# Rotating the queries in the PSUM bank of their projection, with the sine product on POOL

### What is the reference?

```python
q = (x @ wq).reshape(B, S, 32, 128); k = (x @ wk).reshape(B, S, 8, 128); v = (x @ wv).reshape(B, S, 8, 128)
q, k = _rope(q, pos), _rope(k, pos)      # [t1 cos - t2 sin, t1 sin + t2 cos]
scores = einsum('bqhgd,bshd->bhgqs', qg, k) * sm_scale
allowed = (j <= i) & (j > i - 128)
out = einsum('bhgqs,bshd->bqhgd', softmax(where(allowed, scores, min)), v).reshape(B, S, 4096)
x = x + out @ wo                         # of the normalised x
x = x + base(x) + lora_experts(x)        # of the normalised x
```

### What was edited?

The cosine product, the sum and both halves of the split work in the bank of the projection; `rope_cos` goes, and `lora_rows` takes its place for the later adapter rows and for a copy of the first 128 query columns, which feed a matmul from SBUF. The product with the sine moves from VectorE to POOL, behind the slot's normalisation and ahead of its weight remainders. The bank is released by `q_lo` in place of the cosine product.

```diff
             def project_head(s):
-                wait(pe, q_taken, s - 1)
+                wait(pe, q_lo_ready, s - 1)
...
             def transpose_y(b):
                 pe.wait_ge(y_normed, b + 1)
                 if b < 2:
-                    pe.wait_ge(q_taken, SLOTS)
+                    pe.wait_ge(q_lo_ready, SLOTS)
...
             def q_split(s):                                   # ScalarE
                 act.wait_ge(q_added, s + 1)
                 wait(act, scores_done, 2 * s)
-                copy(q_hi[:, :], rope_cos[:, :]).then_inc(q_hi_ready, 1)
+                copy(q_first, pj_bank[s % 2][:, 0:P])
+                copy(q_hi[:, :], pj_bank[s % 2][:, :]).then_inc(q_hi_ready, 1)
...
+            def q_scale(s):                                   # POOL
+                pool.wait_ge(q_swapped, s + 1)
+                nc.gpsimd.tensor_tensor(rope_sin[:, :], rope_sin[:, :], sin_sb[:, :], ALU.mult).then_inc(q_scaled, 1)
...
                 if s:
                     for n in items_at(TICKS + s - 1):
                         scale_item(n)
+                if s + 1 < SLOTS:
+                    q_scale(s + 1)
                 for at in weights_at(TICKS + s):
                     weight_low(at)
...
             def q_cos(s):                                     # VectorE
                 dve.wait_ge(q_swapped, s + 1)
-                wait(dve, scores_done, 2 * s - 1)
-                TT(rope_cos[:, :], pj_bank[s % 2][:, :], cos_sb[:, :], ALU.mult).then_inc(q_taken, 1)
+                TT(pj_bank[s % 2][:, :], pj_bank[s % 2][:, :], cos_sb[:, :], ALU.mult).then_inc(q_turned, 1)
 
             def q_add(s):
-                TT(rope_sin[:, :], rope_sin[:, :], sin_sb[:, :], ALU.mult).then_inc(q_scaled, 1)
-                dve.wait_ge(q_taken, s + 1)
+                dve.wait_ge(q_turned, s + 1)
                 dve.wait_ge(q_scaled, s + 1)
-                TT(rope_cos[:, :], rope_cos[:, :], rope_sin[:, :], ALU.add).then_inc(q_added, 1)
+                TT(pj_bank[s % 2][:, :], pj_bank[s % 2][:, :], rope_sin[:, :], ALU.add).then_inc(q_added, 1)
 
             def q_low(s):
                 dve.wait_ge(q_hi_ready, s + 1)
-                TT(q_lo[:, :], rope_cos[:, :], f32(q_hi[:, :]), ALU.subtract).then_inc(q_lo_ready, 1)
+                TT(q_lo[:, :], pj_bank[s % 2][:, :], f32(q_hi[:, :]), ALU.subtract).then_inc(q_lo_ready, 1)
```

### What did one profiled run look like?

How to read it: one execution, slowest core, us unless ns; L and a number is a source line. 1 busy time by engine, 2 the same in 40 slices (tenths; PEclk the granted TensorE clock), 3 DMA queues, 4 the chain that set the end, 5 groups by cost and what they waited for, 6 DMA issues and landing times.

```text
span 727.6 us, 11242 instructions
## 1 busy us (share of the span) xinstructions
PE 705.7 (97%) x3680; PEld 595.1 (82%) x3680; DVE 512.2 (70%) x1244; ACT 476.8 (66%) x1185; POOL 257.1 (35%) x227
## 2 busy tenths in 40 slices
PE   7999999799999999999999999999999999999987
PEld 5888788588888888888888888888888888887865
DVE  5687767577777676777777777767677777798751
ACT  3565578577777777776777777767777776764310
POOL 6576445233243323332333233323333432324400
PEclk9999999899999999999999999999999999999999
DMA  8488743403030203120313031221222230100011
GB/s 276 150 275 327 265 147 126 164 30 91 16 105 30 91 15 105 30 91 16 105 31 105 26 96 57 63 69 53 69 81 91 59 120 1 30 0 1 1 44 72
DMA packets 44026, 64.12 MB, mean 88 GB/s; under 512 B 3649, under 2 KB 24385, under 8 KB 43969
## 3 DMA queue, kind: packets, MB, share of 16 engines
q1 hardware_dynamic: 43968, 63.41, 26.5%
HBM read 43.47 MB, written 19.92 MB: 87 GB/s over the span
## 4 chain that ended last, share of the span: by engine, by line
PE 87%; POOL 3%; ACT 3%; DVE 2%; DMA 2%; issue 1%; SPq 1%; ACTq 0%; DVEq 0%
PE ob L409 8%; PE pj L411 8%; PE pj L409 8%; PE pj L410 8%; PE ob L410 8%; PE ob L411 8%; PE pv L409 4%; PE pv L411 4%; PE pv L410 4%; PE tl L500 3%; POOL wo_lo L834 3%; PE sc L409 3%; PE sc L410 3%; PE sc L411 3%; PE tu L506 2%; PE sc L484 2%
## 5 line engine op out<-in xcount | busy, mean ns | idle before, releaser
L716 ACT ACTIVATE probs<-probs,row_min 128x256 f32<-128x256 f32 (+1 forms) x256 | 120.4, 471 | 88.7 <-DVE row_min L993 88.7
L866 POOL TENSOR_TENSOR probs<-probs,inv_sum 128x512 f32<-128x512 f32 x64 | 93.9, 1467 | 236.9 <-DVE inv_sum L1000 236.9
L975 DVE TENSOR_TENSOR rope_cos<-pj,cos_sb 128x512 f32<-128x512 f32 x64 | 44.3, 692 | 120.9 <-PE sc L411 88.0
L647 ACT ACTIVATE rope_sin<-pj 64x512 f32<-64x512 f32 x128 | 75.7, 591 | 46.2 <-PE pj L411 45.3
L409 PE MATMUL ob<-wo_hi,oT 128*128 128x512 f32 x256 | 101.9, 398 | 2.0 <-POOL wo_lo L834 2.0
L409 PE MATMUL pj<-xT_hi,wq_hi 128*128 128x512 f32 x256 | 100.8, 394 | 0.0
L411 PE MATMUL pj<-xT_hi,wq_lo 128*128 128x512 f32 x256 | 100.6, 393 | 0.0
L410 PE MATMUL ob<-wo_lo,oT 128*128 128x512 f32 x256 | 100.4, 392 | 0.0
L410 PE MATMUL pj<-xT_lo,wq_hi 128*128 128x512 f32 x256 | 100.4, 392 | 0.0
L411 PE MATMUL ob<-wo_hi,oT 128*128 128x512 f32 x256 | 99.7, 389 | 0.0
L993 DVE CUSTOM_DVE_ANT_0 probs<-sc,band_sb 128x256 f32<-128x256 f32 (+1 forms) x256 | 84.1, 385 | 0.0
(11 more groups left out here) (211 smaller groups left out, 1675.2 us busy)
## 6 DMA issues: line engine op xcount, KB each, us to landing
keys<-oT SPq DMA_DIRECT2D x16, 512.0 KB, 2.7
raw<-in_wq SPq DMA_DIRECT2D x32, 256.0 KB, 2.6
k_sb<-keys SPq DMA_DIRECT2D x16, 512.0 KB, 3.5
v_sb<-values SPq DMA_DIRECT2D x32, 256.0 KB, 4.1
raw<-in_wo SPq DMA_DIRECT2D x32, 256.0 KB, 2.6
values<-pT SPq DMA_DIRECT2D x11, 512.0 KB, 4.3
values<-stage SPq DMA_DIRECT2D x5, 512.0 KB, 5.0
resid<-in_x SPq DMA_DIRECT2D x8, 256.0 KB, 5.4
```

The lines of the kernel that those rows point to most:

```text
L647: return nc.scalar.activation(dst, src, ACT.Copy)
L716: last = nc.scalar.activation(e, e, ACT.Exp, bias=row_min[:, s % SMALL, i:i + 1], scale=-1.0, accum_out=row_sum[:, s % SMALL, i:i + 1])
L866: nc.gpsimd.tensor_tensor(e, e, inv, ALU.mult).then_inc(probs_b_ready, 1)
L975: TT(rope_cos[:, :], pj_bank[s % 2][:, :], cos_sb[:, :], ALU.mult).then_inc(q_taken, 1)
```

### What were the times without the change?

| | before |
|---|---|
| time, median of 3 runs | 727.71 us (725.12 to 727.85) |
| the profiled execution: its own time / its span | 729.41 us / 727.6 us |
| TensorE matmul busy | 705.7 us, 97% |
| VectorE busy | 512.2 us, 70% |
| ScalarE busy | 476.8 us, 66% |
| POOL busy | 257.1 us, 35% |
| TensorE share of the chain that ended last | 87% |
| mean granted TensorE clock | 0.991 |

### What happened to the run time?

The kernel now needs 0.82% more time.

| | before | after |
|---|---|---|
| time, median of 5 runs each | 727.35 us (725.12 to 727.85) | 732.02 us (731.14 to 734.66) |
| ratio to before, 95% interval | | 1.0082 (1.0053 to 1.0111) |
| the profiled execution: its own time / its span | 729.41 / 727.6 us | 731.62 / 729.6 us |
| TensorE / VectorE busy | 705.7 / 512.2 us | 707.7 / 473.4 us |
| ScalarE / POOL busy | 476.8 / 257.1 us | 479.2 / 307.8 us |

What follows compares the result with a forecast made beforehand. The prediction took TensorE to bound the kernel where the change acts, with POOL's order deciding. Its terms, 4.5 + 0.6 + 0.8 - 0.5 = 5.4 us, gave 733.1 us, between 730.0 and 735.5.

Steps and rivals of the forecast that it cites:

- VectorE's relief is worth nothing on its own: Between 250 and 400 us: taking 0.69 us of VectorE out of each of 64 slots shortens nothing by itself.
- Seven times 0.64 us from the order on POOL: Sixth slot of each later head group: two output-weight remainders start 0.64 us later behind the sine product; 4.5 us in all.
- 0.6 us more at the early pair of output weights, through a store: Pair at 127.98 us: the same delay leads through weight loads and a store to another stall, 0.6 us more.
- 0.8 us more at the end, since the first transpose of the normalised result waits for the last q_lo: Near 649.54 us: that transpose and 0.9 us of probability transposes come behind q_lo, itself about 0.5 us earlier; 0.8 us more.
- 0.5 us less at the first head, where the product on VectorE took 1.68 us: First head: gains about 0.5 us, as the product on VectorE took 1.68 us beside POOL.
- the way to an unchanged time: Stalls between 60 and 145 us shrink by 6 us, absorbing the remainders' delay: 727 us; chance of the same time 0.23.

### Why was the prediction right on the main cause and wrong on smaller terms?

The main cause of the loss is the place of the product with the sine in POOL's order of work. POOL runs it ahead of the remainders of two output weights, and in the sixth slot of each later group of heads, seven times in the kernel, TensorE stands waiting for just these. With the product alone moved to POOL, and the rotation left in SBUF, the kernel took 731.87 us against 726.22. With the whole change but the weight remainders ahead of the product it took 727.23, and with the rotation in the PSUM bank but the product left on VectorE 726.62, both not to be told from the kernel before. A second product in the same place lengthened five of the seven slots by another 1.33 to 1.35 us and two by 2.93 and 2.97 us. In the traces of the kernels before and after the loss is 0.57 to 0.61 us in each of the seven slots, 4.14 us in all, and the slots between them keep their length within 0.01 us.

The Trainium skill's page "PSUM — Partial Sum Buffer", section "Engine vs sequencer instructions", says that the queues of ScalarE, VectorE and GpSimd are strict FIFO. The traces agree: in the kernel after both high parts were there at 422.74, and the remainders began at 422.90, when the product was all but done. With the weight remainders put first, the swap that the product needs ended at 419.99, and POOL still stood idle until it could start the first remainder at 420.73; the product came behind both, at 423.23.

- **VectorE's relief is worth nothing on its own.** This held: VectorE was busy 38.8 us less, and apart from slots 4 and 5, around a store whose time differs between executions, no slot became shorter. (Slots are numbered from 0 to 63.)
- **Seven times 0.64 us from the order on POOL.** This held, at 0.59 us: the instruction behind the product starts 1.25 us behind the product's start (421.65 to 422.90), not the 1.29 that was reckoned.
- **0.6 us more at the early pair of output weights, through a store.** This held where it can be read: with the product alone moved, the remainders came 0.55 us later, the store landed in 8.30 us as in the kernel before, and slot 5 was 0.55 us longer. In the trace of the whole change it is hidden: the remainders came 1.66 us later, of which 1.08 us is the later swap and 0.58 us the product, but the store landed in 5.16 us, and slots 4 and 5 became 2.98 us shorter.
- **0.8 us more at the end, since the first transpose of the normalised result waits for the last q_lo.** This step failed: it became 0.25 us less. The last q_lo ended 7.56 us behind the start of slot 62's scores before, and 6.51 us after, so 1.05 us earlier and not 0.5; slot 62 grew by 0.37 us only. Then the prediction stopped one wait too soon: behind the last slot TensorE waits for ScalarE's normalised probabilities, and that wait fell from 1.4 to 0.9 us, most of the 0.62 us that the rest of the tail got back. The two halves of the change show the same sum: the product alone on POOL made slot 62 0.80 us shorter; the bank alone made it 1.16 us longer and the tail behind it 0.60 us shorter (75.78 us against 76.38, both at full clock).
- **0.5 us less at the first head, where the product on VectorE took 1.68 us.** This failed too: 1.16 us of delay at the splits of x, ahead of any changed instruction, became 1.09 at the scores of the first slot, a gain of 0.1 us at most. The first head's sum did come earlier, at 81.75 us and not 82.29 in spite of the delay. But q_lo, which the scores wait for, stands on VectorE behind a key rotation, this behind POOL's product for the keys, and this behind ScalarE's swap of the keys, which the change does not touch: it ended at 84.93 us before and at 86.10 after, later by the same delay.

The sum of 5.4 us is near the measured 4.7 between the medians because the main term was right. The three smaller terms, +0.9 us together in the prediction, came to about +0.2: the early pair 0.55, the end -0.25, the first head -0.07. That the relieved VectorE would shrink the early stalls by 6 us, the way to an unchanged time, didn't happen: with the whole change and the weight remainders first, where all the relief is there and the delay is not, the time was 727.23 us against 726.22, not 6 us less.

### What carries over to other kernels?

An engine that is idle two thirds of the time still has moments at which another engine waits for its next instruction; before work is moved onto it, find these moments in the waits of the engine that bounds the kernel (here 7 waits of 0.3 us for one tile) and see what stands ahead of them in the order of its program. If the moved work has slack and the waited-for work has none, put it behind: exchanging two statements gave the loss back. Work taken off an engine that is hardly waited for brought nothing here by itself.

### What did the runs show of the hardware?

POOL's normalisation of probabilities, which the change does not touch, fell from 1467 to 1044 ns, and to 1045 ns with the rotation in the PSUM bank but the product left on VectorE, where POOL's program is that of before. What changed beside it is VectorE's subtraction for q_lo, which took two inputs from SBUF before and now takes one from PSUM. In the kernel after the two overlap without harm (timeline):

```profile
418.40 1.04 POOL L872 TENSOR_TENSOR probs<-probs,inv_sum 128x512 f32<-128x512 f32 x1 [2.09 <-DVE inv_sum L1009]
...
418.78 0.69 DVE L994 TENSOR_TENSOR q_lo<-pj,q_hi 128x512 fp32r<-128x512 f32 x1 [0.46 <-ACT q_hi L648]
```

With the product alone moved to POOL, both inputs of q_lo are in SBUF, and POOL comes first (timeline):

```profile
420.94 1.04 POOL L870 TENSOR_TENSOR probs<-probs,inv_sum 128x512 f32<-128x512 f32 x1 [2.09 <-DVE inv_sum L1007]
...
421.21 1.32 DVE L992 TENSOR_TENSOR q_lo<-rope_cos,q_hi 128x512 fp32r<-128x512 f32 x1 [0.34 <-ACT q_hi L647]
```

There q_lo takes 1.32 us instead of 0.69. In the kernel before q_lo started first, and it was POOL that took longer (timeline):

```profile
401.60 0.69 DVE L985 TENSOR_TENSOR q_lo<-rope_cos,q_hi 128x512 fp32r<-128x512 f32 x1
401.67 1.52 POOL L866 TENSOR_TENSOR probs<-probs,inv_sum 128x512 f32<-128x512 f32 x1 [3.84 <-DVE inv_sum L1000]
```

The Trainium skill's page "SBUF — State Buffer", section "Who interferes with whom", has it that a VectorE instruction with two SBUF inputs contends with a GpSimd instruction that reads SBUF, and that the order of issue decides which of them is held up. The traces agree, in both orders. With the product alone moved, the longer q_lo used up all that VectorE was relieved of: it was busy 513.5 us, against 512.2 before and 473.4 with the whole change. No slot's length moved with it: the slots between the seven keep theirs within 0.01 us in all three.

The price of a wait of TensorE isn't its length alone: in the kernel that does the product twice on POOL, the same 1.97 us of waiting, 1.70 and 0.27, left the clock at full level in five slots (granted clock 1.00) and was followed by matmuls at half rate in two (0.87 over the slot), for 1.6 us more each. The end of the kernel shows the clock's price as well: from the last slot's scores to the end it took 78.06 us before and 77.44 after with a granted clock of 0.83 and 0.85 in one stretch of 8 us, and 76.38 us with the product alone moved (the tail of before) and 75.76 us with the weight remainders first (the tail of after), where that stretch ran at full clock: 1.68 us for the clock in both pairs. In whole executions it shows too: of 19 runs of the kernel before, five at a mean granted clock of 0.995 had a median of 725.39 us and five at 0.991 one of 728.11. All five runs of the kernel after were at 0.991, so up to about 0.8 us of the 4.7 between the medians may be the clock's: 732.02 less 728.11 is 3.9 us. That is an estimate, as the two sets of runs were taken at different times.
